# Q, K and V of a graph layer: three products of rounded parts, or one plain f32 product

**Profiler page.** One profiled execution on the slowest core, in us unless ns is written; L12 is line 12 of the kernel. 1 busy time (PEld: TensorE's weight loads), 2 busy tenths in 40 slices (PEclk: granted clock), 3 DMA queues, 4 the chain that ended last, 5 costly groups with the idle time before them and its releaser, 6 DMA issues. The chain is left out here.

```text
span 4795.1 us, 69851 instructions
## 1 busy us (share of the span) xinstructions
PE 3045.6 (64%) x16562; PEld 2740.9 (57%) x16562; DVE 2892.1 (60%) x7464; ACT 1089.7 (23%) x2578; POOL 3094.0 (65%) x2659
## 2 busy tenths in 40 slices
PE   5666640000199957887887877788888886555553
PEld 2344430000188847777777877788887875444442
DVE  8855530000566669999999995666666665444442
ACT  0244430000133334554544544000000001111110
POOL 0277777777000047777777775777777774888887
PEclk9856555555555559999999998999999996555555
DMA  1144433444166655555555553444444444555554
GB/s 44 53 105 107 106 79 103 107 107 107 49 191 197 196 149 177 165 173 172 164 176 168 170 171 125 132 131 132 131 132 131 131 128 91 103 100 104 100 103 60
DMA packets 640562, 608.12 MB, mean 127 GB/s; under 512 B 126139, under 2 KB 482672, under 8 KB 640256
## 3 DMA queue, kind: packets, MB, share of 16 engines
q1 hardware_dynamic: 256352, 294.79, 21.0%
q0 software_dynamic: 125440, 157.78, 16.1%
q10 hardware_dynamic: 258720, 154.97, 10.5%
HBM read 369.31 MB, written 238.48 MB: 127 GB/s over the span
## 5 line engine op out<-in xcount | busy, mean ns | idle before, releaser
L1007 POOL DMA_INDIRECT n_t<-scratch_T,n_idx x392 | 491.1, 1253 | 619.7 <-DMA n_idx<-scratch_sums_idx 513.1
L862 POOL DMA_INDIRECT out<-b_mean,b_idx x392 | 640.0, 1633 | 181.1 <-issue 93.6
L1156 PE MATMUL a_psK<-WE,a_kTm 128*128 128x128 f32 x6272 | 755.4, 284 | 0.0
L1156 PEld LDWEIGHTS a_psK<-WE,a_kTm 128*128 128x128 f32 x6272 | 748.5, 201 | 0.0
L1082 PE MATMUL n_psQ<-WN_hi,n_hi 128*128 128x384 f32 x1568 | 577.2, 368 | 231.5 <-DVE n_lo L996 171.8
L826 PE MATMUL b_ps<-b_msg,b_adj 128*128 128x132 f32 (+1 forms) x1568 | 411.2, 443 | 343.4 <-DVE b_msg L780 343.2
L826 PEld LDWEIGHTS b_ps<-b_msg,b_adj 128*128 128x128 f32 x1568 | 353.2, 329 | 394.7 <-issue 364.6
L404 POOL DMA_INDIRECT scratch_E<-n_drows,n_idx x392 | 382.8, 977 | 295.2 <-DVE n_drows L394 180.7
L1082 PE MATMUL n_psQ<-WN_lo,n_hi 128*128 128x384 f32 x1568 | 566.3, 361 | 0.0
L1082 PE MATMUL n_psQ<-WN_hi,n_lo 128*128 128x384 f32 x1568 | 565.7, 361 | 0.0
L1169 DVE SCALAR_TENSOR_TENSOR a_kTm<-a_et,a_psT 128x512 f32<-128x512 int32 x784 | 477.3, 682 | 139.0 <-PE a_psT L1147 139.0
(11 more groups left out here) (148 smaller groups left out, 4981.3 us busy)
## 6 DMA issues: line engine op xcount, KB each, us to landing
n_x<-in_x SPq DMA_DIRECT2D x196, 256.0 KB
b_m<-scratch_M SPq DMA_DIRECT2D x196, 256.0 KB
b_drow<-in_dst_flat SPq DMA_DIRECT2D x196, 256.0 KB
scratch_KV<-n_qkv ACTq DMA_DIRECT2D x98, 512.0 KB
scratch_T<-b_out SPq DMA_DIRECT2D x98, 272.0 KB
scratch_HA<-n_rows ACTq DMA_DIRECT2D x98, 264.0 KB
n_ha<-scratch_HA SPq DMA_DIRECT2D x98, 264.0 KB
scratch_M<-a_srow ACTq DMA_DIRECT2D x98, 256.0 KB
```

What stands on the lines that cost most here:

```text
L862: pool.indirect_dma_start(table[:, :], bass.IndirectOffsetOnAxis(ap=idx[b.slot(4)][:, g:g + 1], axis=0), mean[b.slot(4)][:, g, :], None, c ...
L1007: pool.indirect_dma_start(t0[b.slot(4)][:, g, :], None, d["T0"][:, :], bass.IndirectOffsetOnAxis(ap=idx[b.slot(4)][:, g:g + 1], axis=0)).t ...
L1156: mm = pe.matmul(psK[b.slot(2)][:, g, :], kTm[b.slot(2)][:, t, g * P:(g + 1) * P], keep["WE"][:, t, :], start=(t == 0), stop=(t == ETYPES ...
```

**Timings so far.**

| | before |
|---|---|
| time, median of 3 runs | 4804.33 us (4802.82 to 4805.63) |
| span of the profiled execution | 4795.1 us |
| PE busy over the span | 3045.6 us (64%) |
| DVE busy over the span | 2892.1 us (60%) |
| POOL busy over the span | 3094.0 us (65%) |
| `n_lo` on POOL, L1024 | 98 x 3466 ns |
| `n_lo` on DVE, L996 | 98 x 3267 ns |

**Reference program.**

```python
def _type_matmul(h, W, types):
    out = jnp.zeros_like(h)
    for t in range(W.shape[0]):
        out = out + jnp.where((types == t)[:, None], h @ W[t], 0.0)
    return out

x = x + L0(h, ...)                       # first layer
h = jnp.maximum(_layernorm(x), 0.0)
Q = _type_matmul(h, W_Q, node_type)      # 128 x 128 each, 4 types
K = _type_matmul(h, W_K, node_type)
V = _type_matmul(h, W_V, node_type)
```

**Patch.** The weights are kept once, in f32, and the masked activations `hTm` go into the product as they are. The rounding step on ScalarE and the two subtractions are gone, and with them the buffers `hi` and `lo`; `hTm` has four buffers in place of two. TensorE waits for `hTm` itself. ScalarE's eviction step `products` goes from lag 5 to lag 4. The diff, cut to its core (the weights' preparation loses its rounding and its subtraction as well):

```diff
-        hTm, hi, lo = sb(2, "hTm", [P, NTYPES, ROWS]), sb(4, "hi", [P, NTYPES, ROWS], F32R), sb(4, "lo", [P, NTYPES, ROWS], F32R)
+        hTm = sb(4, "hTm", [P, NTYPES, ROWS])
...
-                    wait(dve, pool_lo_done, b.before(2))
-                    wait(dve, dve_lo_done, b.before(2))
+                    wait(dve, mm_done, b.before(4), G)
...
-                staged(dve, (0, combine), (1, residual), (3, by_type), (4, split_lo))
+                staged(dve, (0, combine), (1, residual), (3, by_type))
...
-                staged(pool, (0, gather), (2, scale), (5, split_lo))
+                staged(pool, (0, gather), (2, scale))
...
-                def split_hi(b):
-                    wait(act, hT_done, b, NTYPES)
-
-                    wait(act, mm_done, b.before(4), G)
-                    act.activation(hi[b.slot(4)][:, :, :], hTm[b.slot(2)][:, :, :], ACT.Copy).then_inc(hi_done[0], 1)
...
-                staged(act, (0, exponential), (2, normalise), (4, split_hi), (5, products))
+                staged(act, (0, exponential), (2, normalise), (4, products))
...
-                    wait(pe, pool_lo_done, b)
-                    wait(pe, dve_lo_done, b)
+                    wait(pe, hT_done, b, NTYPES)
                     for g in range(G):
 
                         wait(pe, qkv_done, b.before(1), G, g + 1)
                         for t in range(NTYPES):
-                            for n, (part, w) in enumerate(((hi, "WN_hi"), (hi, "WN_lo"), (lo, "WN_hi"))):
-                                mm = pe.matmul(psQ[g][:, 0:3 * P], part[b.slot(4)][:, t, g * P:(g + 1) * P], keep[w][:, t, :],
-                                               start=(t == 0 and n == 0), stop=(t == NTYPES - 1 and n == 2))
+                            mm = pe.matmul(psQ[g][:, 0:3 * P], hTm[b.slot(4)][:, t, g * P:(g + 1) * P], keep["WN"][:, t, :],
+                                           start=(t == 0), stop=(t == NTYPES - 1))
                         mm.then_inc(mm_done[0], 1)
```

More of the change, by code:

```diff
@@ L28 @@
 U32 = mybir.dt.uint32
-F32R = mybir.dt.float32r
 ALU = mybir.AluOpType
@@ L138, in prepare @@
         wload = sb("wload", [P, ETYPES, P])
-        wn = sb("wn", [P, NTYPES, 3 * P])
         dcol = sb("dcol", [P, NT], I32)
@@ L149, in prepare @@
         mus_done, same_done, brow_done, brow_st = sem("mus_done"), sem("same_done"), sem("brow_done"), sem("brow_st")
-        prep_done, hi_done = sem("prep_done"), sem("hi_done")
+        prep_done = sem("prep_done")
         with nc.Block() as block:
@@ L159, in _ @@
                 for i, name in enumerate(("W_Q", "W_K", "W_V")):
-                    sp.dma_start(wn[:, :, i * P:(i + 1) * P],
+                    sp.dma_start(keep["WN"][:, :, i * P:(i + 1) * P],
                                  d[name].rearrange("t i o -> i t o")).then_inc(w_ld, 16)
@@ L193, in _ @@
                                   AX.X, ALU.add).then_inc(prep_done, 1)
[L195 to L198, removed]
                 dve.tensor_scalar(mus[:, :], mus[:, :], float(P) ** -0.5, None, ALU.mult).then_inc(mus_done, 1)
@@ L215, in _ @@
                                   drow[:, :, P + 1:P + 2].broadcast_to([Q, K, P]), ALU.is_equal).then_inc(brow_done, 1)
-                dve.wait_ge(prep_done, ETYPES + 3)
+                dve.wait_ge(prep_done, ETYPES + 2)
 def count_edges(nc, one, d):
@@ L895, in finish_0_project_1 @@
         xu_done, qkv_done, turns = one("n1_xu"), one("n1_qkv"), one("n1_turns")[0]
-        hi_done, pool_lo_done, dve_lo_done = one("n1_hi"), one("n1_pool_lo"), one("n1_dve_lo")
-        ON_POOL = 3
         WIDE = 4
@@ L982, in by_type @@
                     wait(dve, t_done, b)
-                    wait(dve, pool_lo_done, b.before(2))
-                    wait(dve, dve_lo_done, b.before(2))
+                    wait(dve, mm_done, b.before(4), G)
                     for t in range(NTYPES):
-                        dve.scalar_tensor_tensor(out=hTm[b.slot(2)][:, t, :], in0=nt[b.slot(4)][:, :], scalar=float(t),
+                        dve.scalar_tensor_tensor(out=hTm[b.slot(4)][:, t, :], in0=nt[b.slot(4)][:, :], scalar=float(t),
                                                  in1=psT[b.slot(2)][:, :], op0=ALU.is_equal,
                                                  op1=ALU.mult).then_inc(hT_done[0], 1)
[L991 to L997, removed]
-                staged(dve, (0, combine), (1, residual), (3, by_type), (4, split_lo))
+                staged(dve, (0, combine), (1, residual), (3, by_type))
             @block.gpsimd
@@ L1215, in gnn @@
             "WX": sb("WX", [P, P + 2 * HEADS]), "WE": sb("WE", [P, ETYPES, P]),
-            "WN_hi": sb("WN_hi", [P, NTYPES, 3 * P], F32R), "WN_lo": sb("WN_lo", [P, NTYPES, 3 * P], F32R),
+            "WN": sb("WN", [P, NTYPES, 3 * P]),
             "bias": sb("bias", [P, P]), "power": sb("power", [P, G]),
```

**Forecast.** ScalarE's order was to decide, making TensorE wait every batch: 10.6 products + 5.2 gap + 2 slow clock, less 0.3 overlap, is 17.5 us, 5.0 more, times 98: +490 us, so 5300 us, range 5130 to 5420.

**Effect.** Run time went up by 9.2%.

| | before | after |
|---|---|---|
| time, median of 3 runs | 4804.33 us | 5244.83 us (5244.50 to 5245.02) |
| ratio after / before, 95% interval | | 1.0916 (1.0897 to 1.0936) |
| span of the profiled execution | 4795.1 us | 5243.1 us |

A forecast was written before the change was run, and what follows sets the result against it.

The forecast's parts named there:

- The gap of a batch: Stage forming Q, K and V: TensorE sits through ScalarE's eviction, stores, exponential and normalisation, then transposes, 5.2 us every batch.
- The products at full clock: Stage forming Q, K and V: 16 f32 products a batch take 10.6 us at the fast clock, against 8.3 before.
- The clock after the gap: TensorE in the Q, K, V stage: after 5 us of idling, four slow microseconds, which cost 2 us a batch.
- The overlap: Q, K, V stage: 0.3 us a batch taken off the summed 17.8 us, leaving 17.5 us.
- The way to the other side: ScalarE's chain hides behind TensorE, unbroken at fast clock, 11.3 us a batch; kernel ends at 4690 us; chance of faster 0.07.

**Why the prediction was right, and which term was off.**

The forecast was 5300 us (5130 to 5420), slower with a chance of 0.91; measured were 5244.83 us.

**The main cause.** The stage became serial because ScalarE's eviction of a batch moved one turn earlier in its program, from lag 5 to lag 4. ScalarE then normalises a batch only after it has evicted the products that TensorE runs just ahead of that batch's transposes, so TensorE waits through ScalarE's work once a batch: from 2200 to 2800 us it did so 35 times in 35 batches. With the eviction put back at lag 5 and everything else of the change kept, the kernel took 4639.97 us where before took 4796.03 us: 156 us faster than before, and about 597 us faster than with the change (+440.5 against -156.1 us). A batch takes 16.95 us with the change and 10.76 us with the lag put back. The plain f32 products are not what made the kernel slower.

**The gap of a batch: right.** The prediction added up eviction 0.5, two stores 1.45, exponential 1.2, normalisation 1.6 and transposes 0.4, 5.2 us. The trace shows 5.24 us from the last eviction to the next product: 0.49, then 1.60 until the exponential starts, 1.20 until normalisation starts, 1.63 for that, and 0.32 until the first product. That it is this chain was shown by taking one link out: with the stores issued behind the normalisation the gap fell to 3.54 us and the kernel to 5028.85 us.

**The products at full clock: right, in part by luck.** 16 f32 products were to take 10.6 us, worked out from the next stage's edge products of 128 columns; unbroken they take 10.3 us (2.58 us between the evictions of two tiles, four products each), 10.49 with the latency of the last. The working does not give that figure: an edge record of 284 ns less 0.16 us of latency leaves 0.12 us for 128 columns, so 0.36 to 0.37 for 384, where the prediction put 0.34, and 16 products of two such records come to 11.5 to 11.9 us. The 284 ns are a mean over both clocks; the median of these records is 275 ns, and from it the same working gives 11.0 us. Before the change the same sums took 48 records 0.173 us apart, 8.3 us, at full clock.

**The clock after the gap: right in kind, too large.** The step that was mis-sized is the four slow microseconds that were to cost 2 us a batch. The granted clock is 0.51 for 2.5 us after the gap and 1.00 from then on; the products take 11.67 us in place of 10.49, so the term is 1.18 us. Filling the gap with products that nobody reads confirmed it: the clock stayed at 1.00, and the kernel took 5123.95 us, 1.15 us a batch less, though it did more. The Trainium skill, "TensorE: Matmul & The Clock Gate", section "HAM oscillation — how this bites in real kernels", describes DMA waits that send the clock down in each tile of a loop, and advises to restructure that loop so that TensorE stays at the fast clock. The trace agrees, for waits that another engine's program makes: 0.51 after the gap read here, with products just as long (11.56 to 12.19 us) in the other batches, and 1.00 with the gap filled.

**The overlap: not there.** 0.3 us were taken off for overlap. The trace has 5.24 + 11.67 + 0.04 = 16.95 us, nothing hidden. Predicted 17.5, measured 16.95: 0.55 us on 98 batches is 54 us, the distance between 5300 and 5245. The total came nearer than its parts: the clock was put 0.8 us too high, and the overlap took 0.3 of that off again.

**The way to the other side: real, one step away.** The prediction named 4690 us for the case that ScalarE's chain hides behind TensorE. That is the kernel with the eviction at lag 5: 4639.97 us, with TensorE busy from end to end at 10.76 us a batch (11.3 was estimated). Dropping the rounding and the two subtractions, net of the longer f32 products, was worth 156 us; the early eviction gave it back nearly four times over.

**What lag 5 had hidden.** In the kernel before, moving the eviction alone to lag 4 took it from 4796.03 to 5701.52 us in one run. The lag costs +905 us with rounded parts and about +597 us with f32 products; so the two halves of the change are not a small loss and a large one that add up by themselves, but a gain of 156 us that an order of steps turned into a loss.

**What to carry to other kernels.**

When a step is taken out of a software pipeline, the steps behind it should not simply move up: draw, for each in-order engine, which turn of its neighbour every step waits for, and see whether two engines now wait for each other within one turn. The sign of it in a profile is a pair of groups that each idle on the other, here ScalarE on the products and TensorE on the normalised rows; the price here was every instruction between the two waits, in full, the issue of stores included. A gap on TensorE can be paid twice: here 5.24 us a batch in waiting, and 1.2 us more in the slow clock behind it.

**What the runs showed of the hardware.**

- VectorE's subtraction of 128 x 512 took 3.3 us in the kernel before, and most of that was not its own cost. By groups from 2200 to 2800 us, the kernel before, and then the kernel before with the eviction at lag 4:

```profile
L996 DVE TENSOR_TENSOR n_lo<-n_hTm,n_hi 128x512 fp32r<-128x512 f32 x48 | 160.9, 3353 | 0.0
...
L939 DVE TENSOR_TENSOR n_tot<-n_t 128x16 f32<-128x16 f32 x48 | 7.8, 162 | 0.0
```

```profile
L939 DVE TENSOR_TENSOR n_tot<-n_t 128x16 f32<-128x16 f32 x28 | 94.8, 3387 | 0.0
...
L996 DVE TENSOR_TENSOR n_lo<-n_hTm,n_hi 128x512 fp32r<-128x512 f32 x28 | 19.4, 692 | 242.1 <-ACT n_hi L1050 242.1
```

  On the timelines, first the kernel before, then with the eviction at lag 4:

```profile
2607.29 3.47 POOL L1024 TENSOR_TENSOR n_lo<-n_hTm,n_hi 128x1536 fp32r<-128x1536 f32 x1 [0.18 <-PE n_psQ L1082]
2608.01 3.30 DVE L996 TENSOR_TENSOR n_lo<-n_hTm,n_hi 128x512 fp32r<-128x512 f32 x1
```

```profile
2617.69 0.69 DVE L996 TENSOR_TENSOR n_lo<-n_hTm,n_hi 128x512 fp32r<-128x512 f32 x1 [8.04 <-ACT n_hi L1050]
2618.30 3.39 DVE L939 TENSOR_TENSOR n_tot<-n_t 128x16 f32<-128x16 f32 x1
```

  Where GpSimd's own subtraction had started first (2607.29 against 2608.01 us), VectorE's took 3353 ns on average. Where VectorE's started first (2617.69 against 2618.01 us) it took 692 ns, and the next one, of 16 columns, took 3387 ns in place of 162 and ended just after GpSimd's. In both kernels the VectorE instruction that came second, each time one with two SBUF inputs, stood until GpSimd was done or nearly done. The Trainium skill, "SBUF — State Buffer", section "Who interferes with whom", says that a VectorE instruction with two SBUF inputs contends with a GpSimd instruction that reads SBUF, and that the order of issue decides which one waits. The trace agrees. Such standing counts as busy: of the 561 us that VectorE shows busy in these 600 us of the kernel before, some 128 us (48 times 3353 less 692 ns) are an instruction that stands.
- An f32 product of 384 columns shows as two records 0.32 us apart at full clock, 0.645 us together, against 0.173 us for one float32r record: 3.7 times. The Trainium skill, "FP8 and Floating Point Precision", section "TensorE Precision Notes", gives four passes through the array for true FP32. The measured 3.7 is near that. So three float32r products (0.52 us) are the cheaper sum for TensorE alone. They still lost by 156 us, with the eviction at lag 5 in both kernels: TensorE idled 2.5 us a batch for the remainders, and its granted clock was 0.91 from 2200 to 2800 us against 1.00.
- The same wait does not always cost the clock: with the two stores issued behind the normalisation, TensorE idled 2.25 us ahead of one batch's transposes and 2.14 us ahead of the next, and the products behind them took 12.20 and 10.49 us. Nor does the length of the wait alone tell which: two batches in a row from 2272 us on were each preceded by 2.15 us of idling, and their products took 12.28 and 10.58 us. What decides it stays open.
